# Casting whole-number weights on ScalarE, and a new order at the start of the closing stage

**Profiler page.** How to read it: one execution, slowest core, us unless ns; L and a number is a source line. 1 busy time by engine, 2 the same in 40 slices (tenths; PEclk the granted TensorE clock), 3 DMA queues, 4 the chain that set the end, 5 groups by cost and what they waited for, 6 DMA issues and landing times. The chain is left out here.

```text
span 1325.7 us, 22967 instructions
## 1 busy us (share of the span) xinstructions
PE 1211.4 (91%) x8126; PEld 899.6 (68%) x8126; DVE 949.7 (72%) x2397; ACT 689.3 (52%) x1443; POOL 321.7 (24%) x410
## 2 busy tenths in 40 slices
PE   6978978999999999999789999999988799999997
PEld 6956633333333333333689999999977678888886
DVE  7766978999999999960456555655572778888873
ACT  3432246778887778876345455545443423333332
POOL 0000023466653211421000000000041644444110
PEclk9997968999999999997799999999988899999999
DMA  8298564344754655301414532454233412222100
GB/s 307 37 244 260 203 147 94 62 90 108 161 109 73 156 89 80 58 12 29 164 56 171 179 119 86 167 179 136 69 127 122 117 43 68 68 66 64 33 17 32
DMA packets 84370, 145.85 MB, mean 110 GB/s; under 512 B 13188, under 2 KB 48966, under 8 KB 84144
## 3 DMA queue, kind: packets, MB, share of 16 engines
q1 hardware_dynamic: 78112, 130.73, 36.0%
q0 software_dynamic: 6144, 13.65, 4.0%
HBM read 92.68 MB, written 52.30 MB: 109 GB/s over the span
## 5 line engine op out<-in xcount | busy, mean ns | idle before, releaser
L1243 ACT ACTIVATE probs<-scoreT 128x512 f32<-128x512 f32 (+3 forms) x768 | 328.7, 496 | 112.3 <-PE scoreT L1190 102.6
L1190 PEld LDWEIGHTS scoreT<-qst,kst 64*128 64x128 f32 x720 | 119.2, 188 | 201.2 <-ACT probs L1243 188.5
L1190 PE MATMUL scoreT<-qst,kst 64*128 64x512 f32 (+1 forms) x720 | 231.9, 414 | 18.8 <-ACT probs L1243 17.5
L164 DVE CUSTOM_DVE_ANT_0 score<-score,queue 128x128 f32<-128x128 f32 (+2 forms) x480 | 226.8, 510 | 25.2 <-PE score L153 23.8
L153 PE MATMUL score<-kst,qst 62*128 62x512 f32 (+1 forms) x720 | 239.7, 414 | 5.4 <-POOLq L67 4.6
L1169 PE MATMUL outps<-probs,vst 128*17 128x512 f32 (+3 forms) x1536 | 166.7, 507 | 6.1 <-POOL probs L1100 3.1
L166 DVE TENSOR_REDUCE rowmax<-score 128x1 f32<-128x512 f32 x240 | 162.2, 686 | 10.8 <-PE score L153 9.3
L1100 POOL TENSOR_SCALAR_AFFINE_SELECT probs<-probs 128x512 f32<-128x512 f32 x128 | 81.3, 636 | 258.8 <-ACT probs L1243 258.6
L1650 DVE TENSOR_TENSOR hlo<-hidden,hhi 128x320 fp32r<-128x320 f32 x128 | 80.7, 630 | 76.3 <-ACT hhi L1591 76.3
L1591 ACT CAST hhi<-hidden 128x320 fp32r<-128x320 f32 x128 | 58.9, 460 | 133.7 <-DVE hidden L1646 133.7
L153 PEld LDWEIGHTS score<-kst,qst 62*128 62x128 f32 x720 | 119.8, 190 | 10.0 <-issue 4.8
(11 more groups left out here) (297 smaller groups left out, 3157.1 us busy)
## 6 DMA issues: line engine op xcount, KB each, us to landing
qk_parts<-parts SPq DMA_DIRECT2D x32, 512.0 KB, 4.5
qst<-qk_parts SPq DMA_DIRECT2D x90, 128.0 KB, 5.4
kst<-qk_parts SPq DMA_DIRECT2D x90, 128.0 KB, 6.2
fresh<-in_L_ffn_wg SPq DMA_DIRECT2D x8, 1024.0 KB, 7.2
fresh<-in_L_ffn_wu SPq DMA_DIRECT2D x8, 1024.0 KB, 9.2
raw<-in_L_ffn_wd SPq DMA_DIRECT2D x8, 1024.0 KB, 11.8
queues<-zeros SPq DMA_DIRECT2D x10, 512.0 KB, 7.2
queue<-queues SPq DMA_DIRECT2D x8, 640.0 KB, 4.9
```

The source lines that it names most:

```text
L164: return nc.vector.tensor_tensor_reduce(out=bank, in0=bank, in1=g.causal[:, BANK - width:BANK], scale=1.0, scalar=-3e38, op0=ALU.add, op1= ...
L1190: nc.tensor.matmul(place(u, m)[:, low:BANK], stack(u)[1][part, pair, j * P:(j + 1) * P], stack(u)[0][part, pair, qc * BANK + low:(qc + 1) ...
L1243: nc.scalar.activation(probs[s % 3][:, h, off:BANK], place(u, m)[:, off:BANK], ACT.Exp).then_inc(exp_done, 1)
```

**Old kernel.**

| | before |
|---|---|
| median of 3 runs | 1323.93 us (1320.17 to 1330.66) |
| the profiled execution's own time | 1327.52 us |
| its span in the profile | 1325.7 us |
| TensorE busy | 1211.4 us, 91% |
| VectorE busy | 949.7 us, 72% |
| ScalarE busy | 689.3 us, 52% |
| GpSimd busy | 321.7 us, 24% |
| mean granted TensorE clock | 0.959 |

**Task.**

```python
xn = _layernorm(x)
s = _L0_attn_ref(xn, Wq, Wk, Wv, Wout)        # causal attention, then its projection by Wout
g = _silu(_L0_ffn_ref(xn, router_w, wg, wu, wd))  # 8 experts, top 2, capacity 640
...
# in _L0_ffn_ref: each token's two answers, weighted and added
contrib = gathered * (sw * keep.astype(x.dtype))[:, None]
out = jnp.zeros_like(xf).at[st].add(contrib)
...
x = x + s * g
xn = _layernorm(x)
# recurrence: u = xn @ W_in + b_in; h[t] = -exp(log_A) * h[t-1] + u[t] * B_vec; y = h @ C + xn * D
s = _L1_attn_ref(xn, W_in, b_in, log_A, B_vec, C, D)
# gated feed-forward, weights int32 in -127..127
wg = w_gate.astype(x.dtype) * (1.0 / 127.0)   # and w_up, w_down
gate, up = xn @ wg.T, xn @ wu.T
g = _silu((_silu(gate) * up) @ wd.T)
x = x + s * g
```

**Modification.** The three casts of whole-number weights move from GpSimd to ScalarE, into steps 3, 6 and 9 of the last expert. At the start of the closing stage ScalarE makes the high part of chunk n before it keeps the projection of chunk n - 2, the exponential of the decay comes after chunk 3's high part instead of first, and mixing, gate, adding and variance of chunk 0 come one to three chunks later.

```diff
+        SCALE_AT = (3, 6, 9)
...
-                for j in range(2 * B - 1):
+                for j in range(2 * B):
                     scale_attn(j)
-                for m in range(MATS):
-                    pool.wait_ge(raw_in[m], PRIME + 16 * (E + 2))
-                    nc.gpsimd.tensor_scalar(raw[m][:, 0:WHOLE], raw[m][:, 0:WHOLE].bitcast(I32), SCALE, None,
-                                            ALU.mult).then_inc(scaled_done, 1)
-                scale_attn(2 * B - 1)
...
                         nc.scalar.copy(hhi[:, f, cols], hidden[n % 2][:, :]).then_inc(hhi_done, 1)
+                        if not more and n in SCALE_AT:
+                            m = SCALE_AT.index(n)
+                            act.wait_ge(raw_in[m], PRIME + 16 * (E + 2))
+                            nc.scalar.mul(raw[m][:, 0:WHOLE], raw[m][:, 0:WHOLE].bitcast(I32), SCALE).then_inc(scaled_done, 1)
...
-                def projections(first, last):
-                    for i in range(first, last):
-                        for s in range(2):
-                            attn_hi(i * 2 + s + 1, 1 - s)
-                            keep_projection(i * 2 + s, s)
...
                 def first():
-                    act.wait_ge(g.vecs_in, 64)
-                    nc.scalar.activation(decay[:, :], vecs[:, 2, :], ACT.Exp).then_inc(decay_step, 1)
-                    attn_hi(0, 0)
-
-                    projections(0, B // 2)
-                    gate_first(0, 0)
-                    projections(B // 2, B - 1)
-                    attn_hi(2 * B - 1, 1)
+                    for n in range(2 * B):
+                        attn_hi(n, n % 2)
+                        if n >= 2:
+                            keep_projection(n - 2, n % 2)
+                        if n == B - 1:
+                            act.wait_ge(g.vecs_in, 64)
+                            nc.scalar.activation(decay[:, :], vecs[:, 2, :], ACT.Exp).then_inc(decay_step, 1)
+                        if n == 2 * B - 2:
+                            gate_first(0, 0)
...
                     for n in range(2 * B):
                         attn_lo(n, n % 2)
-                        if n == 0:
+                        if n == B - 1:
                             dve.wait_ge(decay_step, PRIME + 1)
                             nc.vector.tensor_scalar(decay[:, :], decay[:, :], -1.0, None, ALU.mult).then_inc(decay_step, 1)
-                        if n == B - 1:
+                        if n == B + 1:
                             mix(0, 0, 0)
-                        if n == B:
+                        if n == B + 2:
                             add_first(0, 0, 0)
-                        if n == B + 1:
                             variance(0, 0)
-                        if n == B + 2:
+                        if n == B + 3:
                             root(0, 0)
                             scale_rows(0, 0)
-                        if n == B + 3:
                             mix(1, 1, 0)
```

**Predicted.** TensorE was taken to bound both touched stretches, losing time to VectorE. From 1323.9 us, 4 us net in the last expert (about 7 removed, 3 charged) and 4 us in the closing stage gave 1316 us, range 1307 to 1324 us.

**Effect.** Change in run time: -0.69%.

| | before | after |
|---|---|---|
| median of 12 runs each | 1321.65 us (1313.11 to 1330.66) | 1311.39 us (1306.42 to 1319.60) |
| ratio to before | | 0.9931, 95% interval 0.9909 to 0.9953 |
| span of the profiled execution | 1325.7 us | 1305.6 us |
| TensorE busy | 1211.4 us | 1198.9 us |
| GpSimd busy, instructions | 321.7 us, 410 | 312.6 us, 407 |

A forecast was written before the change was run, and what follows sets the result against it.

The forecast's parts named there:

- Two gains of like size: Last expert and closing stage: 4 us gained in each, taken off 1323.9 us.
- The stall in the last expert: about 7 us of stall and slow clock removed: Last expert: TensorE's 5.6 us stand for a split, then 4 us at clock 0.60, some 1.5 us more, would go.
- ScalarE's casts: 1.45 us each, 3 us charged: Last expert: three added ScalarE casts, 4.4 us in all, partly hidden by two buffers; 3 us charged for delayed block copies.
- 4 us net: Last expert: about 7 us of stall and slow clock removed, less 3 us charged for ScalarE's casts.
- The rival in which ScalarE would need 4.1 us for a cast: Last expert: ScalarE casts as slowly as GpSimd, 12.3 us in its line, closing gain lost: 1330 us; no separate chance given.
- VectorE slows down while GpSimd works: Last expert: VectorE crawls while GpSimd casts, a subtraction beside the casts taking 3.07 us, so TensorE stands 5.6 us.
- The exponential leaves the front: 1.5 us: Start of the closing stage: moving the exponential from the front was to gain about 1.5 us.
- The wait behind the mixing: 6.3 us in one wait: Closing stage start: of TensorE's 12.6 us wait for low parts, 6.3 us were laid to VectorE standing at the mixing.
- The projections end 6 us earlier, and 4 us of it last: Closing stage: eight projections end some 6 us earlier, the second mixing only about 4 us earlier, so 4 us is counted.
- the second mixing would be the limit: Closing stage: first mixing and gate become the limit, and the second mixing ends only about 4 us earlier.

**Why the prediction was right in size, and where it was wrong.**

The prediction was 1316 us from 1323.9 us: about 4 us gained in the last expert and 4 us in the closing stage. Measured were 9.1 us (ratio 0.9931, interval 0.9909 to 0.9953, 1311.39 us), within the range of 1307 to 1324 us. Of the 4.6 us between 1316 and 1311.39 us, 2.3 us are the starting point: twelve runs before have a median of 1321.65 us, the three that the forecast started from 1323.9 us. Two gains of like size was right: with the casts on ScalarE alone the kernel was 4.6 us faster, with the new closing order alone 3.8 us.

**The main cause.** In the last expert GpSimd's casts of 1536 columns held VectorE's subtractions of two SBUF tiles off, 3.07 us instead of 0.49 us. TensorE stood 5.6 us behind them and then ran at a granted clock of 0.60. Without those casts the last expert takes 38.13 us instead of 42.89 us (39.61 us with only the casts moved). The proof is a pair of kernels with the new closing order and the casts on GpSimd: with casts of 1536 columns the last expert takes 43.85 us and the ratio to before is 0.9971; with each cast in two instructions of 768 columns the subtractions beside them take 0.49 to 0.53 us, the last expert takes 36.38 us and the ratio is 0.9919. The second cause is the closing order: TensorE no longer stands 5.33 us in one piece behind the mixing and then runs 27 matmuls at a clock of 0.50, and the eight projections take 34.80 us instead of 38.40 us. VectorE used to idle 3.76 us for the gathered answers in front of the mixing; now that the mixing comes later in its program it idles 0.54 us.

**The stall in the last expert: about 7 us of stall and slow clock removed.** Right. It was 0.49 us and 5.59 us of idle time. Twelve matmuls then ran some 0.27 us apart instead of 0.147 us, about 1.4 us more: 7.5 us.

**ScalarE's casts: 1.45 us each, 3 us charged.** The duration was right, 1.48 us each. The charge came out near by luck in part: TensorE waits 2.7 us for splits in four pieces, but only two of them, 0.82 us each, lie right behind the second and the third cast. One of 0.64 us stands before the second group of transposes, and one of 0.39 us behind the subtraction that GpSimd's scaling of the attention holds to 0.93 us. With only the casts moved that subtraction took 2.38 us, and the waits came to 4.2 us. The sums agree: 7.5 - 2.7 = 4.8 us, and the stretch got 4.76 us shorter; 7.5 - 4.2 = 3.3 us, and there it got 3.28 us shorter. So the forecast of 4 us net lies inside a spread of 3.3 to 4.8 us that the meeting of these two instructions makes. The rival in which ScalarE would need 4.1 us for a cast had no part.

**VectorE slows down while GpSimd works.** This step was too wide. Four casts of 1024 columns beside the last expert, which nobody waited for, slowed no subtraction, and the kernel kept its gain (0.9936). Casts of 1536 columns that nobody waited for made them 2.0 to 2.8 us. What the prediction took for "GpSimd is busy" was "GpSimd's instruction is wide". The number came out right because the casts in question were wide. The Trainium skill, page SBUF — State Buffer, section "Who interferes with whom", says that a VectorE instruction with two SBUF inputs contends with a GpSimd instruction that reads SBUF. The same page of the Trainium skill, section "SBUF: two separate sides", says that the one that starts first keeps the shared ports for its whole instruction and the other is blocked. The scaling of two tiles in the kernel before agrees: beside it the subtraction that began at 978.73 us ended at 980.63 us, and the scaling ended at 980.28 us. The casts don't: beside 768 or 1024 columns no subtraction took longer than 0.53 us, and beside 1536 columns the wait ended about 1.0 us before the cast did. Here the measurement decides. GpSimd's and VectorE's timelines before:

```profile
977.92 2.36 POOL L1489 TENSOR_TENSOR state<-state,shares 128x1024 f32<-128x1024 f32 x1
```

```profile
978.73 1.90 DVE L1650 TENSOR_TENSOR hlo<-hidden,hhi 128x320 fp32r<-128x320 f32 x1 [0.59 <-ACT hhi L1591]
```

**The exponential leaves the front: 1.5 us.** Wrong. Only 0.38 us came of it, and putting the exponential back in front cost 0.37 us. The table load and the exponential had filled a time in which the first high part would have waited anyway for GpSimd to prime the stage's semaphores. The prediction counted the work ahead of the first instruction and didn't ask what else that instruction waits for.

**The wait behind the mixing: 6.3 us in one wait.** Misread. The longest of TensorE's waits for low parts was the entry into the stage, and it is still there at 5.98 us. The wait behind the mixing was 5.33 us. It ended not with VectorE's wait for the answers at 1035.77 us but only behind the mixing itself, with a low part made from 1039.12 us on. And it did not vanish: 1.38 us and 2.96 us remain before the seventh and eighth projections, since VectorE still does the mixing, adding and variance of chunk 0 before their low parts.

**The projections end 6 us earlier, and 4 us of it last.** Both terms were too large by the traces. They end 0.38 + 3.60 = 4.0 us earlier, and 1.9 us is given back. That the second mixing would be the limit was right, but it ends 2.1 us earlier and not 4 us (41.6 us after the last row copy starts, before 43.8 us). The low part of chunk 0 comes 0.85 us later behind its copy, as VectorE is still at that mixing, whose four multiplications took 3.28 us beside a GpSimd product instead of 1.14 us; and the product for the recurrence runs at a granted clock of 0.51 instead of 0.66, 1.1 us. That leaves 2.1 us in this pair of traces. Six traces with the changed closing order leave 1.0 to 3.8 us against the kernel before, and the times of the closing order alone say 3.8 us (ratio 0.9971, 0.9946 to 0.9996), so the size of this term isn't known better than that. The give-back by the low clock had no term in the sum.

The touched stretch got 6.83 us shorter in the two traces; the ratio of the times says 9.1 us, the two medians 10.3 us. The 6.83 us lie within the interval of the ratio (6.2 to 12.0 us), and the difference isn't assigned to anything: before the last expert, where nothing was edited, the two executions already stood 11.65 us apart.

**What to carry to other kernels.**

When VectorE crawls beside GpSimd, look at which GpSimd instruction lies beside it and how wide it is before you move the work to another engine: cutting the same casts from 1536 to 768 columns freed VectorE as well as moving them did, and cost ScalarE nothing. Before you count a removed instruction at the head of a stage as gained, ask what the next instruction waits for anyway. And take the longest wait of a group from the timeline, not from the group's sum: the same pair of names can hold the entry into a stage and the wait that you mean to remove.

**What the runs showed of the hardware.**

A GpSimd cast from int32 to float32 holds off a VectorE subtraction of two SBUF tiles when it is 1536 columns wide, in one row or in three, and not at 768 or 1024 columns. Where between 1024 and 1536 the border lies wasn't tried. In the kernel before, the first cast of 4.1 us began at 965.69 us and so ended near 969.8 us; the subtraction beside it ended at 967.04 + 2.24 = 969.28 us. If its own work is the last 0.49 us of that, it was let in 3.1 us into the cast, about 1.0 us before its end. The other two casts give the same 3.1 us. GpSimd's spans in a profile are rough, so these are estimates. Why the cast lets it in early, and why narrow ones never hold it off, these runs don't tell. The product of VectorE that reads one operand from PSUM stayed at 0.47 to 0.49 us beside all of these.

Beside a GpSimd product of 128x1024 in the closing stage VectorE's multiplication with only one tile as input was lengthened too: one took 2.49 us instead of 0.34 us, and with the old order a copy of eight columns took 2.39 us instead of 0.17 us.

A half-width cast costs little more: six of 768 columns took 12.9 us, three of 1536 columns 12.3 us. On ScalarE the same 1536 columns took 1.48 us, on GpSimd 4.1 us.
